# Fused layer norm and masked attention: ScalarE's copies and exps regrouped within a two-step period, and a load issued four steps later

## What was changed

ScalarE's loop goes over pairs of steps: the copies of tiles k-3 and k-2 come first and then the exps of tiles k and k+1, where they alternated before (copy, exp, copy, exp). The very first exp is taken ahead of the loop. SyncE issues the load of the next pair's values at step 12 of 16, where it was step 8; the wait ahead of that load stays.

```diff
@@ SyncE, batch @@
                     pair = k // (2 * UT)
-                    if k % (2 * UT) == UT and not (last and pair == PAIRS - 1):
+                    if k % (2 * UT) == UT + 4 and not (last and pair == PAIRS - 1):
                         if not (first and pair == 0):
                             wait_apart(sp, weighed, b * US + 2 * pair, sp_passed)
                         load_v(b + (pair + 1) // PAIRS, (pair + 1) % PAIRS)
@@ ScalarE @@
             def batch(b, first, last):
-                for k in range(BT):
+                if first:
+                    exp(b, 0)
+                for k in range(1, BT, 2):
                     if k % UT == TAKE_AT and (not first or k >= TAKE_BACK * UT):
                         o_high(b, k // UT - TAKE_BACK)
                     if not first or k >= LAG:
                         keep_half(b, k - LAG)
+                        keep_half(b, k + 1 - LAG)
                     exp(b, k)
+                    if not (last and k == BT - 1):
+                        exp(b, k + 1)
 
             def flush(b):
                 o_high(b, -2)
-                for k in range(-LAG, 0):
+                for k in range(1 - LAG, 0):
                     keep_half(b, k)
                 o_high(b, -1)
```

## The computation

```python
h = relu(layernorm(x))                     # over the last axis
q, k, v = h @ Wq + bq, h @ Wk + bk, h @ Wv + bv
scores = einsum('bqhd,bkhd->bhqk', q, k) / sqrt(64)
scores = scores + (1.0 - adj)[None, None] * -1e9
attn = softmax(scores, axis=-1)
out = einsum('bhqk,bkhd->bqhd', attn, v)
return x + (out @ Wo + bo)
```

## Baseline

| | |
|---|---|
| median of 3 runs | 4202.75 us (4201.85 to 4204.9) |
| the profiled execution | 4195.42 us |
| its span | 4193.6 us |
| granted TensorE clock, mean | 0.985 |
| PE busy | 3899.7 us (93%) |
| DVE busy | 2552.2 us (61%) |
| ACT busy | 2125.8 us (51%) |
| POOL busy | 1307.2 us (31%) |
| PE busy in 1400 to 4100 us (second stage) | 2490.87 of 2700 us |

### Its profile

The page is one execution under the profiler, slowest core; times in us unless marked ns, Lnnn a source line. Parts: engine busy times, 40 slices in busy tenths (PEclk is TensorE's granted clock), DMA queues, the critical chain, the costliest instruction groups (busy, mean ns, idle before and its releaser), DMA issues.

```text
span 4193.6 us, 91331 instructions
## 1 busy us (share of the span) xinstructions
PE 3899.7 (93%) x33280; PEld 2596.1 (62%) x33280; DVE 2552.2 (61%) x5117; ACT 2125.8 (51%) x3606; POOL 1307.2 (31%) x1158
## 2 busy tenths in 40 slices
PE   7999999999889999999899999999899999999898
PEld 6888888888645555555555555555555555555555
DVE  5434343434267767676767767676767767676765
ACT  3222222223166656565656656565656656565654
POOL 0000000000034444444444444444444444444443
PEclk9999999999989999999999999999999999999999
DMA  5535454545353444434443444434443444433441
GB/s 206 220 147 213 154 213 153 211 159 205 143 120 89 105 114 100 105 84 107 107 106 82 107 108 110 103 87 107 107 107 82 106 108 111 103 93 101 106 106 46
DMA packets 186799, 517.98 MB, mean 124 GB/s; under 512 B 19200, under 2 KB 19200, under 8 KB 186368
## 3 DMA queue, kind: packets, MB, share of 16 engines
q1 hardware_dynamic: 186368, 512.31, 42.6%
HBM read 310.91 MB, written 201.33 MB: 122 GB/s over the span
## 4 chain that ended last, share of the span: by engine, by line
PE 33%; issue 15%; DVE 14%; ACT 6%; DMA 3%; POOL 1%; SPq 0%; DVEq 0%; ACTq 0%; POOLq 0%
DVE s_ps L599 10%; PE s_ps L660 10%; PE t_ps L674 9%; PE y_ps L702 8%; PE o_ps L690 7%; ACT pT L566 3%; ACT probs L560 2%; DVE low L599 1%; DVE pT L610 1%; DMA out<-xy 1%; ACT oT_hi L574 1%; DMA xy<-in_x 1%; DVE xy L623 0%; POOL xy L537 0%; POOL probs L532 0%
## 5 line engine op out<-in xcount | busy, mean ns | idle before, releaser
L532 POOL TENSOR_SCALAR probs<-probs,recip 128x1024 f32<-128x1024 f32 x1024 | 1147.3, 1120 | 2835.2 <-DVE recip L605 2835.2
L560 ACT ACTIVATE probs<-s_ps,low 128x1024 f32<-128x1024 f32 x1024 | 1141.6, 1115 | 895.4 <-DVE low L599 835.9
L599 DVE CUSTOM_DVE_ANT_0 s_ps<-s_ps,mask 128x1024 f32<-128x1024 f32 x1024 | 1254.6, 1225 | 119.3 <-PE s_ps L660 107.6
L610 DVE COPY pT<-t_ps 128x512 f32<-128x512 f32 x1024 | 698.2, 682 | 771.1 <-PE t_ps L674 771.0
L674 PEld LDWEIGHTS t_ps<-ident,probs 64*128 64x128 f32 x16384 | 651.8, 140 | 740.4 <-issue 689.8
L690 PE MATMUL o_ps<-pT,v_sb 128*64 128x512 f32 x4096 | 1016.5, 618 | 26.4 <-ACT pT L566 18.5
L674 PE MATMUL t_ps<-ident,probs 64*128 64x64 f32 x16384 | 723.4, 227 | 204.8 <-ACT pT L566 128.0
L660 PE MATMUL s_ps<-k_hl,q_hh 64*128 64x512 f32 x4096 | 739.8, 431 | 27.1 <-DMA k_hl<-qk_scratch 24.5
L566 ACT COPY pT<-t_ps 128x512 f32<-128x512 f32 x1024 | 593.3, 579 | 269.2 <-PE t_ps L674 240.2
L690 PEld LDWEIGHTS o_ps<-pT,v_sb 128*64 128x64 f32 x4096 | 253.2, 138 | 400.7 <-issue 374.0
L297 DVE SCALAR_TENSOR_TENSOR lo_out<-qk_ps,bqk,hi_out 128x1024 fp32r<-128x1024 f32 x128 | 164.3, 1284 | 436.3 <-ACT hi_out L223 436.3
(11 more groups left out here) (58 smaller groups left out, 3821.0 us busy)
## 6 DMA issues: line engine op xcount, KB each, us to landing
qk_scratch<-hi_out SPq DMA_DIRECT2D x128, 512.0 KB, 2.6
qk_scratch<-lo_out SPq DMA_DIRECT2D x128, 512.0 KB, 2.6
q_hh<-qk_scratch SPq DMA_DIRECT2D x128, 512.0 KB, 6.3
q_ll<-qk_scratch SPq DMA_DIRECT2D x128, 512.0 KB, 9.2
k_hl<-qk_scratch SPq DMA_DIRECT2D x256, 256.0 KB, 10.8
xs<-in_x SPq DMA_DIRECT2D x16, 2048.0 KB, 9.7
v_scratch<-v_out SPq DMA_DIRECT2D x16, 2048.0 KB, 14.1
v_sb<-v_scratch SPq DMA_DIRECT2D x64, 512.0 KB, 3.8
```

The lines of the kernel that those rows point to most:

```text
L532: nc.gpsimd.tensor_scalar(probs[:, j, :], probs[:, j, :], recip[:, j:j + 1], 1.0, ALU.mult, ALU.mult).then_inc(normed, 1)
L560: nc.scalar.activation(probs[:, j, :], s_ps[k % 2][:, :], ACT.Exp, bias=low[:, j:j + 1], scale=-1.0, accum_out=total[:, j:j + 1]).then_inc ...
L599: nc.vector.tensor_tensor_reduce(ps, ps, mask[:, qt, :], 1.0, 3.0e38, ALU.add, ALU.min, low[:, j:j + 1]).then_inc(masked, 1)
L610: nc.vector.tensor_copy(pT[:, half, hd, :, (2 * (qt % 4) + 0) * HD:(2 * (qt % 4) + 1) * HD], t_ps[0][:, :].rearrange("p (t n) -> p t n", t ...
```

## On the chip

The kernel needs nearly the same time, 0.42% more.

The change makes the kernel slower: 4224.08 us (median of 5 runs, 4215.93 to 4225.37) against 4202.75 us (4196.95 to 4210.81), a ratio of 1.0042 with a 95% interval of 1.0029 to 1.0055. The profiled execution has a span of 4223.2 us, the granted TensorE clock is 0.977 on average where it was 0.985. The busy times hardly tell anything (PE is TensorE, DVE is VectorE, ACT is ScalarE, POOL is GpSimd): PE 3954.7 us (94%), DVE 2572.7 us (61%), ACT 2150.3 us (51%), POOL 1306.7 us (31%).

What follows compares the result with a forecast made beforehand. The prediction took a loop through four engines to bound the plain periods, with a second loop nearly as long remaining. About 19 us from plain periods plus 5 us from the values' load made 24 us, giving 4179 us, range 4140 to 4203.

Steps and rivals of the forecast that it cites:

- the gain of the plain periods: Second-stage periods without projection or weighed-values copy: 0.07 us each, 17 a batch over 16 batches, about 19 us.
- the values' load: SyncE's later load removes most of GpSimd's 14.9 us wait for x; about a third reaches the path, estimated 5 us.
- the wait for ScalarE's copy: Plain periods: TensorE's transpose waits for a copy behind an exp; copy comes about 1.3 us earlier, wait leaves the path.
- a second loop: Plain periods: second exp through score, transpose, VectorE's copy and masking to next second exp, 4.69 us against 4.76.
- The periods in which ScalarE also copies the weighed values: Second-stage periods said to hang on VectorE's unchanged order; given no gain.
- the projection periods: Second-stage periods with a projection, said to be filled by TensorE; given no gain.
- The rival of the prediction: ScalarE-bound: second exp 0.06 us later in 24 periods a batch, 4226 us; chance of slower 0.09.

## Review

### Why the prediction was wrong

**The main cause of the measured outcome.** The forecast was 4179 us, faster; the kernel took 4224.08 us. The regrouping puts the first exp of the next batch (step 64) at the end of ScalarE's loop body, so that ScalarE's jump back to the head of the loop comes behind that exp. ScalarE then stands still for 6.7 to 7.0 us at each of the 13 jumps, TensorE's next transpose waits for ScalarE's copy, and the period at the head of a batch grows from 5.47 to 10.85 us. The kernel before with this jump moved, and nothing else, was slower by 1.71% (4263.03 us where the kernel before took 4189.88). The whole change with the jump put back ahead of that exp was faster than the kernel before by 1.12% (4139.27 us against the same 4189.88).

**Why the jump costs more there.** Two things make the price, and the runs took each away. In the old place ScalarE's jump lies beside TensorE's stall of 3.14 us at its own jump, and ScalarE's stop there is itself shorter: 3.0 to 3.6 us in all 13 heads of the kernel before, of which 0.7 to 1.7 us stick out behind VectorE's copy of the same tile. In the new place there is little to hide it (with the jump put back, ScalarE waits there 1.52 us for TensorE's transpose), and the jump falls later into a 3 MB load of q and k, which fills the DMA engines (share 1.03 in the 6.3 us in which TensorE does nothing). With that one load issued behind the jump, which stayed in the new place, the stop of 6.7 to 7.0 us shrank to 1.35 to 1.62 us and the kernel took 4148.34 us, 1.25% faster than the kernel before measured beside it (4199.6). So what ScalarE waits for at the jump is held up by this load. The traces point to an instruction packet of 8 KB: in all 13 heads of the change one starts 5.90 to 6.03 us behind the exp of step 64 and ScalarE goes on 2.0 to 2.15 us behind its start; with the load moved away it starts 0.97 to 1.23 us behind the exp. The profile doesn't name the engine that a packet is for, so that these are ScalarE's own instructions is inferred from this regularity. The Trainium skill, in "Runtime: NRT & Kernel Launch", section "Instruction fetch mechanics", says that an engine fetches its instructions in blocks of 16 KiB by DMA, and that a taken branch to a target outside the two blocks at hand stops it until the block has come. The trace agrees with the stop (6.78 us at the jump in the change); the packets at it are of 8 KB, and the link to the load is what the runs add. Why the load delays the packet by 5 us, and in the kernel before, with the jump in its old place, by only 1 to 2 us, stays open.

**The step that failed.** The prediction summed the gain of the plain periods and of the values' load to 24 us and took that as the whole; the head of a batch, like all periods outside the plain ones, was put at nothing. It followed the order of ScalarE's operations within a period and did not ask where the loop body now ends, though the diff shows it: the exp of step 0 ahead of the loop in the first batch alone, and the exp of step k + 1 at the end of every body. About 65 us (by putting the jump back in the change) to 72 us (by moving it alone in the kernel before) were missing from the sum for that.

**Right: the mechanism in the plain periods.** The prediction said that the regrouping takes the wait for ScalarE's copy off the path, that a period of 4.76 us is then held by a second loop (from exp through score, transpose, VectorE's copy and masking to exp), and that this loop takes 4.69 us. The trace after shows 4.53, 4.76 and 4.67 us in a run of three plain periods (from step 27 to 33) where all had been 4.75 or 4.76; the mean is 4.65. TensorE's waits for ScalarE's copy, 114.0 us in 200 waits from 1400 to 4100 us before, are no longer in the list of waits. The periods in which ScalarE also copies the weighed values were given nothing, and three of them went from 5.45 to 5.49 us, one to 5.57.

**Right in sign, too small: both gains.** The regrouping without the moved jump and with the values' load in its old place gained 0.80%, about 34 us, where 19 were forecast; a plain period gains 0.11 us on average and not 0.07. But the number 34 is in part luck. By the traces (batches 1 to 14) the plain periods gained 25 us; the projection periods, which were given nothing, lost 9 (three of the eight grew by 0.1 to 0.2 us with the values' load at either step, a fourth only with it in its old place, the others stayed); and 19 us came from a single period of a batch, from step 35 to 37, in which TensorE had stood still for 3.1 us in 7 of 14 batches and now did in two. The prediction had no term for that, and its cause stays open. The values' load four steps later, alone in the kernel before, gained 0.34%, about 14 us, where 5 were forecast; 9 of them lie in the one period of a batch in which GpSimd had waited for x. That is more than half of its 14.9 us of waiting, where the prediction took a third to reach the path.

**The rival of the prediction.** It was that copy and two exps in a row make ScalarE the bound, with 4226 us. The measured time is close to that by accident: in the plain periods the second exp is still released by VectorE, and they became shorter.

### What to carry to other kernels

Where a software pipeline runs over a hardware loop, an engine's jump back is an operation with a place in the order: look at which operation ends the body on each engine, and what the engine has to wait for anyway at that point. A change that rotates one engine's body by a step can cost more than it gains in every period; put the seam where the engine idles, and keep large loads from being in flight there. Reading two traces side by side by the period, with the head and end of a batch as rows of their own, finds such a cost at once, where the sums of busy time hardly differ.

### What the runs showed of the hardware

- The same jump of ScalarE, behind the exp of step 64, cost 6.7 to 7.0 us of idle time in all 13 cases while the 3 MB load was in flight, and 1.35 to 1.62 us when the load was issued later; the period from step 1 to 3 is 5.45 us there, as in the kernel before. TensorE's stall at its own jump is 3.0 to 3.7 us in the heads of batches with the load and 3.0 to 3.3 us without.
- An instruction packet of 8 KB starts 2.0 to 2.15 us before ScalarE goes on in each of these 13 stops, and it starts 5 us later with the load in flight (5.90 to 6.03 us behind the exp, and 0.97 to 1.23 us without).
- The stall has an aftermath on TensorE. At the head of a batch shown above, in the 6.3 us in which no matmul ran, the granted clock fell (0.81 on average), and it was 0.51 in the next 4.5 us, close to 1.2 GHz of 2.4. A tile's transposes took 1.12 us there and 0.66 to 0.71 us in the plain periods. The kernel before shows the same dip behind TensorE's own stall in some heads (1.12 us at 2270.88). Which stall the dip follows differs: in the change the first transposes behind TensorE's own stall took 0.71 us in 5 of the 13 heads, as in the one shown, and 1.12 us in the other eight.
